# Second layer of a two-layer block: score matmuls on two row groups, FFN and attention output in one PSUM sum one tile behind, weighting on GpSimd

## The edit

- Scores: the 48 rows of the queries are loaded twice, at partitions 0 and 64, and the key quarters 0 and 2 lie at partitions 0 to 47, 1 and 3 at 64 to 111. The two matmuls of a half take one row group each. The last quarter has a place of its own in `kst` and its read no longer waits for layer 0's use of `xqf`.
- FFN: all of it is done for the tile before. One turn computes the 512 hidden rows into one bank, with the bias as four matmuls of one row, and ScalarE applies ReLU to 512 columns at once. The FFN's output and the attention output are summed in one bank in one turn and added to x by one VectorE instruction. The fourth turn ("none") is empty; it only keeps the rotation of the banks. In tile 0 all four turns are empty, and tile 15's FFN comes after the loop.
- Joining the halves: the differences to the row's minimum are made on GpSimd from two subtractions and a minimum with zero instead of from a reduction on VectorE.
- Weighting: ScalarE copies the transposed factors out of PSUM, and GpSimd multiplies them with v; only for the last tile VectorE does it as before.

```diff
@@ -25,13 +25,15 @@
 
 
 NS, BUFS = 2, 4
-OTHERS = {14: "A", 20: "C", 26: "B", 32: "D"}
+OTHERS = {10: "hidden", 16: "replicate", 23: "output", 29: "none"}
 HALVES = [(h, s) for s in range(NS) for h in range(H1)]
 NC = len(HALVES)
 TURNS = list(HALVES)
 for _p in sorted(OTHERS):
     TURNS.insert(_p, OTHERS[_p])
 AT = {v: k for k, v in OTHERS.items()}
+BANK = {v: 2 * (k % BUFS) for k, v in OTHERS.items()}
+GROUP = (0, 64)
 
 EARLY = 8
 EXPERTS, FF = 8, 512
...
@@ -124,9 +126,10 @@
         vT = sb("vT", [P, S])
         rem = sb("rem", [P, 2, 2, P])
         parts = sb("parts", [P, 2, 3, 2, P], BF16)
-        kst = sb("kst", [ROWS, 3, H1, QUART], BF16)
+        kst = sb("kst", [P, NS, H1, QUART], BF16)
         fT = sb("fT", [P, 6, NS * H1])
         frep = sb("frep", [P, P])
+        frT = sb("frT", [P, P])
         lnm = sb("lnm", [P, T, NS * H1])
         lz = sb("lz", [P, T, NS * H1])
         optT = sb("optT", [P, P])
@@ -140,11 +143,10 @@
         prod = yTs[:, 1]
         xsc = sp[:, 1].rearrange("p (u t k) c -> p u t k c", u=2, k=2)
 
-        kst3 = xqf[:].rearrange("p a b -> p (a b)").bitcast(BF16).rearrange("p (h n) -> p h n", h=H1)
         qst = xnT[:, 0:S].bitcast(BF16).rearrange("p (h n) -> p h n", n=P)[:, 0:H1, :]
         w1e = xkT[:, 0:FF]
         w2e = xkT[:, FF:2 * FF].rearrange("p (f c) -> p f c", f=FC)
-        hT = xkT[:, 2 * FF:3 * FF].rearrange("p (f c) -> p f c", f=FC)
+        hT = xkT[:, 2 * FF:3 * FF]
 
         scr_k = nc.dram_tensor("scr_k", [3, P, S], BF16, kind="Internal").ap()
         scr_q = nc.dram_tensor("scr_q", [len(PAIRS), P, S], BF16, kind="Internal").ap()
...
@@ -261,19 +263,20 @@
                     sp_.dma_start(scr_q[a:a + n, :, tok(t)].rearrange("j p n -> p j n"),
                                   parts[:, u, i:i + 1, 0, :].broadcast_to([P, n, P])).then_inc(scr_w[u], 16)
 
-            def read_keys(q, dst, signal):
+            def read_keys(q, signal):
 
                 for u in (0, 1):
                     sp_.wait_ge(scr_w[u], (q * (TQ // 2) + TQ // 2) * 64)
                 src = scr_k.rearrange("j (d h) n -> (j d) h n", h=H1)
+                r = GROUP[q % 2]
                 for a, n in ((0, 3), (3, 2), (5, 1)):
-                    sp_.dma_start(dst[a * D1:(a + n) * D1], src[0:n * D1, :, bass.ds(q * QUART, QUART)]
-                                  ).then_inc(signal, 16)
-
-            with sp_.Fori(0, NQ - 1) as q:
+                    sp_.dma_start(kst[r + a * D1:r + (a + n) * D1, q // 2],
+                                  src[0:n * D1, :, q * QUART:(q + 1) * QUART]).then_inc(signal, 16)
+
+            for q in range(NQ - 1):
                 for j in range(TQ):
                     write_parts(q * TQ + j, j % 2)
-                read_keys(q, kst[:, bass.ds(q, 1)].rearrange("p a h n -> p (a h) n"), kst_in[0])
+                read_keys(q, kst_in[0])
             write_parts(T - 4, 0)
 
 
@@ -283,7 +286,8 @@
 
             def read_q(t, g):
                 hs = slice(g * 8, g * 8 + 8)
-                sp_.dma_start(qst[0:ROWS, hs, :], qsrc[:, hs, tok(t)]).then_inc(q_in[g], 16)
+                for r in GROUP:
+                    sp_.dma_start(qst[r:r + ROWS, hs, :], qsrc[:, hs, tok(t)]).then_inc(q_in[g], 16)
 
 
             sp_.wait_ge(scr_w[0], (T // 2 - 1) * 64)
@@ -296,15 +300,13 @@
             sp_.wait_ge(gate_step, 4)
             e = sp_.value_load(gidx[0:1, 0:1], min_val=0, max_val=EXPERTS - 1)
             sp_.dma_start(w1e, W1[bass.ds(e, 1)].rearrange("e c f -> (e c) f")).then_inc(exp_in, 16)
-            sp_.dma_start(c1T[:], b1[bass.ds(e, 1), :].rearrange("e (p f) -> p (e f)", f=FC)).then_inc(exp_in, 16)
+            sp_.dma_start(c1r[:], b1[bass.ds(e, 1), :]).then_inc(exp_in, 16)
             write_parts(T - 1, 1)
             sp_.dma_start(w2e, W2[bass.ds(e, 1)].rearrange("e (p f) c -> p (e f) c", f=FC)).then_inc(exp_in, 16)
             sp_.dma_start(outb[:, 1, :], b2[bass.ds(e, 1), :].broadcast_to([P, C])).then_inc(exp_in, 16)
 
 
-            sp_.wait_ge(q_done, T)
-            sp_.wait_ge(ffx_ready, T)
-            read_keys(NQ - 1, kst3[0:ROWS], kst_in[3])
+            read_keys(NQ - 1, kst_in[3])
             ov = out.rearrange("a (t p) d -> (a t) p d", p=P)
             with sp_.Fori(1, T) as t:
 
@@ -436,13 +438,16 @@
 
                 m = lnm[:, bass.ds(t, 1), :].rearrange("p a (h s) -> p (a h) s", s=NS)
                 z = lz[:, bass.ds(t, 1), :].rearrange("p a (h s) -> p (a h) s", s=NS)
-                d, e, w = (fT[:, k, :].rearrange("p (h s) -> p h s", s=NS) for k in range(1, 4))
+                e, w = (fT[:, k, :].rearrange("p (h s) -> p h s", s=NS) for k in range(2, 4))
                 n = t * 5
 
                 pool.wait_ge(l_slots, (t + 1) * NC)
-                pool.wait_ge(mn_ready, t + 1)
-                pool.tensor_tensor(d, fT[:, 0, 0:H1].unsqueeze(2).broadcast_to([P, H1, NS]), m,
-                                   ALU.subtract).then_inc(comb, 1)
+                g = fT[:, 0, :].rearrange("p (h s) -> p h s", s=NS)
+                pool.tensor_tensor(g[:, :, 0], m[:, :, 1], m[:, :, 0], ALU.subtract).then_inc(mn_ready, 1)
+                pool.tensor_tensor(g[:, :, 1], m[:, :, 0], m[:, :, 1], ALU.subtract).then_inc(mn_ready, 1)
+                pool.wait_ge(mn_ready, t * 2 + 2)
+                pool.tensor_tensor(fT[:, 4, 0:1], fT[:, 0, 0:1], cst[:, 3:4], ALU.add)
+                pool.tensor_scalar(fT[:, 1, :], fT[:, 0, :], 0.0, None, ALU.min).then_inc(comb, 1)
 
                 pool.wait_ge(comb_e, t + 1)
                 pool.tensor_tensor(w, z, e, ALU.mult).then_inc(comb, 1)
@@ -457,7 +462,10 @@
                 pool.tensor_tensor(frep[:].rearrange("p (d h) -> p d h", d=D1),
                                    fT[:, 4:5, 0:H1].broadcast_to([P, D1, H1]),
                                    fT[:, 5:6, 0:H1].broadcast_to([P, D1, H1]), ALU.mult).then_inc(comb, 1)
-
+                if not last:
+
+                    pool.wait_ge(ft_ready, t + 1)
+                    pool.tensor_tensor(optT[:], vT[:, tok(t)], frT[:], ALU.mult).then_inc(opt_ready, 1)
 
             pool.wait_ge(exp_in, 64)
             pool.tensor_tensor(outb[:, 2, :], outb[:, 0, :], outb[:, 1, :], ALU.add).then_inc(biased, 1)
@@ -657,16 +665,17 @@
                 act.wait_ge(comb, t * 5 + 1)
                 act.activation(fT[:, 2, :], fT[:, 1, :], ACT.Exp).then_inc(comb_e, 1)
 
-            def hidden(t, g):
-
-                act.wait_ge(h_done, t * 2 + g + 1)
+            def hidden(t):
+
+                act.wait_ge(h_done, t + 1)
                 if later(t):
-                    act.wait_ge(ffn_done, t * 2)
-                b = 2 * (AT["AB"[g]] % BUFS)
-                for n in range(2):
-                    f = 2 * g + n
-                    last = act.activation(hT[:, f, :], ps[:, b, n * P:(n + 1) * P], ACT.Relu, bias=c1T[:, f:f + 1])
-                last.then_inc(h_ready, 1)
+                    act.wait_ge(o_done, t)
+                act.activation(hT, bank(BANK["hidden"]), ACT.Relu).then_inc(h_ready, 1)
+
+            def replicated(t):
+
+                act.wait_ge(f_done, t + 1)
+                copy(frT[:], ps[:, BANK["replicate"], 0:P], ft_ready)
 
             def attend(t, lagged, start=0):
                 for p, turn in enumerate(TURNS):
@@ -676,13 +685,16 @@
                         exp_half(t, turn, 2 * (p % BUFS))
                     if lagged and p == 3:
                         combine_exp(t - 1)
-                    if turn in ("A", "B"):
-                        hidden(t, "AB".index(turn))
+                    if lagged and turn == "hidden":
+                        hidden(t - 1)
+                    if lagged and turn == "replicate":
+                        replicated(t - 1)
 
             attend(0, False, EARLY)
             with act.Fori(1, T) as t:
                 attend(t, True)
             combine_exp(T - 1)
+            hidden(T - 1)
 
 
         @block.vector
@@ -964,37 +976,19 @@
 
             tiles(dve, step, 2)
 
-            def row_maxima(t):
-
-                dve.wait_ge(l_max, (t + 1) * NC)
-                if later(t):
-                    dve.wait_ge(comb, t * 5)
-                dve.tensor_reduce(fT[:, 0, 0:H1], lnm[:, bass.ds(t, 1), :].rearrange("p a (h s) -> p (a h) s", s=NS),
-                                  AX.X, ALU.min).then_inc(mn_ready, 1)
-
             def weigh(t):
 
                 dve.wait_ge(f_done, t + 1)
-                if later(t):
-                    dve.wait_ge(o_done, t)
-                dve.tensor_tensor(optT[:], vT[:, tok(t)], ps[:, 2 * (AT["A"] % BUFS) + 1, 0:P], ALU.mult
+                dve.wait_ge(o_done, t)
+                dve.tensor_tensor(optT[:], vT[:, tok(t)], ps[:, BANK["replicate"], 0:P], ALU.mult
                                   ).then_inc(opt_ready, 1)
 
             def finish(t):
 
                 dve.wait_ge(o_done, t + 1)
-                dve.wait_ge(ffn_added, (t + 1) * 2)
+                dve.wait_ge(biased, 2)
```

(124 more changed lines are left out.)

## The program it belongs to

```python
h, scale = 16, 1.0 / math.sqrt(d // 16)
x_proj = (x @ w_in.T + b_in).reshape(b, l, h, -1)
q, k, v = jnp.split(x_proj, 3, axis=-1)
att = jnp.einsum('blhd,bmhd->blmh', q, k) * scale
att = jax.nn.softmax(att, axis=2)
opt = jnp.einsum('blmh,blhd->blhd', att, v).reshape(b, l, d)   # v of the query's own row
attn = opt @ w_out.T + b_out
...
hid = jax.nn.relu(jnp.einsum('bnh,bhf->bnf', x, w1) + c1[:, None, :])   # 128 -> 512
ffn = jnp.einsum('bnf,bfh->bnh', hid, w2) + c2[:, None, :]              # 512 -> 128
x = x + attn + ffn        # attn and ffn of the normalised x
```

## The kernel as it stood

| | us |
|---|---|
| time, median of 3 (lowest, highest) | 907.75 (907.06, 908.54) |
| profiled execution, span | 907.1 |
| TensorE busy in the span | 813.0 |
| VectorE busy in the span | 818.4 |
| ScalarE busy in the span | 795.6 |
| GpSimd busy in the span | 185.9 |

### Profiler output for the unedited kernel

One profiled execution on the slowest core, in us unless ns is written; L12 is line 12 of the kernel. 1 busy time (PEld: TensorE's weight loads), 2 busy tenths in 40 slices (PEclk: granted clock), 3 DMA queues, 4 the chain that ended last, 5 costly groups with the idle time before them and its releaser, 6 DMA issues.

```text
span 907.1 us, 13693 instructions
## 1 busy us (share of the span) xinstructions
PE 813.0 (90%) x3255; PEld 344.4 (38%) x3255; DVE 818.4 (90%) x1161; ACT 795.6 (88%) x1868; POOL 185.9 (20%) x243
## 2 busy tenths in 40 slices
PE   5667999999976899999999999999999999999996
PEld 4556788778852222213122222212213122222212
DVE  6764999999986799999999999999999999999996
ACT  3883788777875799999999999999999999999996
POOL 4412554455442010110101101010110101101010
PEclk9997999999995555555555555555555555555555
DMA  6000113131314000000000000000000000000000
GB/s 169 1 1 1 28 27 48 26 61 26 48 35 84 8 5 12 0 12 7 4 12 0 12 7 4 7 4 12 0 12 7 4 12 0 12 7 4 12 0 6
DMA packets 45391, 16.69 MB, mean 18 GB/s; under 512 B 35383, under 2 KB 44988, under 8 KB 45244
## 3 DMA queue, kind: packets, MB, share of 16 engines
q1 hardware_dynamic: 45372, 16.47, 8.7%
HBM read 10.70 MB, written 5.77 MB: 18 GB/s over the span
## 4 chain that ended last, share of the span: by engine, by line
ACT 38%; issue 26%; PE 24%; DVE 7%; DMA 2%; SPq 1%; ACTq 1%; POOL 1%; DVEq 0%; POOLq 0%
ACT ps L578 24%; PE ps L1205 9%; ACT sp L560 9%; DVE lnm L855 5%; PE ps L1305 2%; PE ps L1182 2%; PE ps L1165 2%; PE ps L1153 2%; PE ps L1296 2%; PE ps L1289 1%; DMA xqf<-scr_k 1%; ACT pTs L475 1%; PE ps L1134 1%; ACT xkT L668 1%; PE ps L1197 1%
## 5 line engine op out<-in xcount | busy, mean ns | idle before, releaser
L855 DVE TENSOR_REDUCE lnm<-ps 128x1024 f32 (+1 forms) x512 | 587.1, 1214 | 29.1 <-PE ps L1205 24.9
L578 ACT ACTIVATE ps<-ps,lnm 128x1024 f32<-128x1024 f32 x512 | 556.9, 1088 | 26.3 <-DVE lnm L855 24.0
L1205 PE MATMUL ps<-kst,xnT 48*128 48x512 bf16 x768 | 411.4, 614 | 33.4 <-ACT ps L578 7.7
L1205 PEld LDWEIGHTS ps<-kst,xnT 48*128 48x128 bf16 x768 | 64.4, 108 | 390.9 <-ACT ps L578 347.6
L1205 PE MATMUL ps<-xqf,xnT 48*128 48x512 bf16 x256 | 161.3, 630 | 0.0
L444 POOL TENSOR_TENSOR fT<-fT,lnm 128x32 f32<-128x32 f32 x16 | 3.9, 246 | 490.0 <-ACT ps L578 490.0
L560 ACT ACTIVATE sp<-sp,z 128x128 f32<-128x128 f32 x256 | 99.0, 395 | 1.9 <-DVE z L834 1.7
L578 ACT ACTIVATION_READ_ACCUMULATOR ps<-ps,lnm (+1 forms) x512 | 99.5, 194 | 0.0
L405 POOL TENSOR_TENSOR sp<-sp,z 128x512 f32<-128x512 f32 x64 | 65.3, 1041 | 115.5 <-DVE z L843 115.5
L560 ACT ACTIVATION_READ_ACCUMULATOR sp<-sp,z 128x1 f32 x256 | 49.7, 194 | 0.0
L1134 PE MATMUL ps<-xqf,wqT 128*128 (+1 forms) x256 | 35.5, 296 | 10.8 <-POOL win L374 10.4
(11 more groups left out here) (160 smaller groups left out, 723.2 us busy)
## 6 DMA issues: line engine op xcount, KB each, us to landing
xnT<-scr_q SPq DMA_DIRECT2D x32, 96.0 KB, 2.2
scr_k<-parts SPq DMA_DIRECT2D x16, 96.0 KB, 1.9
scr_q<-parts SPq DMA_DIRECT2D x16, 96.0 KB, 1.9
kst<-scr_k SPq DMA_DIRECT2D x3, 384.0 KB
xs<-in_L_attn_x SPq DMA_DIRECT2D x4, 256.0 KB, 3.1
biasm<-in_alibi SPq DMA_DIRECT2D x1, 1024.0 KB, 5.6
scr_q<-parts SPq DMA_DIRECT2D x16, 64.0 KB, 1.7
out<-x SPq DMA_DIRECT2D x16, 64.0 KB, 1.6
```

Of the source, the lines that this page charges most:

```text
L578: act.activation(bank(b, 2), bank(b, 2), ACT.Exp, bias=col(lnm), accum_out=col(lz)).then_inc(l_slots, 1)
L855: dve.tensor_reduce(lnm[:, bass.ds(t, 1), i:i + 1].rearrange("p a b -> p (a b)"), bank(b, 2), AX.X, ALU.max, negate=True).then_inc(l_max, 1)
L1205: last = pe.matmul(ps[:, b + n, :], qst[0:ROWS, h, :], rhs, start=True, stop=True)
```

## Measured

Slower: a run takes 6.7% more time than it did.

The changed kernel takes 969.0 us (median of 4, 968.5 to 970.3), the kernel before, run beside it, 908.1 us (907.1 to 909.2): 6.7% slower, ratio 1.067, 95% interval 1.0655 to 1.0685. The forecast was 892.5 us.

What follows compares the result with a forecast made beforehand. Three engines nearly full, in step, over four pairs of banks in the second layer were taken as the bound. Tile 36.2 + 0.1 + 1.0 + 0.4 = 37.7 us, with tile 0 and tail about 15 us less: 892.5 us, range 884 to 900.

Steps and rivals of the forecast that it cites:

- The step that failed: Second layer, hidden turn: eight matmuls in one piece of about 2.3 us, with a ScalarE bubble of 0.3 to 0.5 us behind.
- The term of 0.4 us: Second layer, per tile: the ScalarE bubble behind the hidden turn, put at 0.4 us of the tile's 37.7 us.
- a mere help: Second layer: score matmuls side by side shorten TensorE's pair and the way from free bank to maximum; no full gain expected.
- the wait for the last keys: Tile 0 of the second layer: its wait of 5 us stays, while one more us goes there without FFN.
- ScalarE's savings: Second layer, per tile: one hidden activation of 512 columns and one copy of 0.36 us, 1.0 instead of 1.44 us.
- The tail: The kernel's end: grows by an estimated 0.8 us, with more small steps on GpSimd.
- The way to the slower side: Row groups not overlapping and a hidden-turn bubble of 1.5 us or more per tile: about 912 us; chance of slower 0.03.
- The sum itself: Whole kernel: tile 0.95 us less, 14 us over 15 tiles, tile 0 one us, tail 0.8 us more: about 15 us less.

## Looking back

### Why the prediction was wrong

The main cause: the hidden turn (TensorE's work for all 512 hidden rows of a tile) now holds TensorE for 6.1 us in one piece, that is without a pair of score matmuls in between, while the banks already filled feed ScalarE for only 3.2 us of it. ScalarE waits 4.4 us per tile there, VectorE 5.0 us. The four one-row bias matmuls per tile do that: without them the kernel took 906.3 us instead of 969.0, and with the bias on ScalarE, where it had been, also 906.3 us, against 908.1 us of the kernel before.

- **The step that failed.** The prediction put the eight matmuls of the hidden turn at about 2.3 us and the wait behind them at 0.3 to 0.5 us. It had read a timeline row of four records in 1.16 us as four matmuls. It was two: each fp32 matmul leaves two records, about 0.54 us together. Eight would be 4.3 us by that, and they were 6.1. The term of 0.4 us measured 4.4 us, and with it 60 us of the result. The kernel before had already shown the two records: its groups by line, from 480 to 880 us, have 84 of them for these matmuls, beside 42 activations that each read the 128 columns of one matmul:

```profile
L1296 PE MATMUL ps<-xn1T,xkT 128*128 x84 | 24.0, 440 | 0.0
```

- **What the order cost.** One-row and 128-row matmuls alternate, and at every change the weight load starts 0.22 us late: 0.76 us each instead of 0.54. With the same eight matmuls in two blocks the turn took 4.3 us and the kernel 940.6 us. So the alternation costs 28 us, and the four extra matmuls 34 us. In two blocks the bias also went to a bank of its own and the sums did not accumulate; that these differences cost nothing is argued, not tested. By the Trainium skill, TensorEngine Tiling (Array Packing), Key Properties, a change of tiling mode drains TensorE. If matmuls of one row and of 128 rows are in different modes, which no run shows, the trace agrees, with 0.22 us at each change.
- **The output turn was left out of the sum.** The FFN's output and the attention output, joined into one piece of 2.4 us, make ScalarE wait 1.27 us per tile. The kernel with the bias on ScalarE (906.3 us) is still 20 us slower than the one with row groups alone (886.0 us), and with the output cut into two turns 10.5 of these came back (895.8 us). What is left per tile, 0.5 us, fits the wait of 0.34 us that remains there and the 0.14 us by which the copy of the factors stretches a step; no run took these out.
- **Length, not total.** With the hidden matmuls unchanged but spread over two turns the kernel took 954.2 us. One rule fits the kernels with row groups and the new order: ScalarE waits for the length of the piece less 1.1 us less its own work in the turn. Pieces of 6.1, 4.3, 3.05, 2.4, 2.2 and 1.6 us give 4.4 (the piece it was read from), 2.6, 1.6, 1.3, 0.5 and 0.5 us; measured were 4.4, 2.5, 1.6, 1.3, 0.6 and 0.3. With the bias on ScalarE, 1.13 us of its own work behind the piece of 2.2 us, it gives no wait, and none was there.
- **What was right, and what was too small.** The row groups do overlap: a pair of score matmuls of 48 rows takes 0.61 us instead of 1.03. By the Trainium skill, TensorEngine Tiling (Array Packing), Theoretical Speedup, a contraction of at most 64 rows allows up to twofold; the trace agrees, with 1.7. Put alone into the kernel before, together with the earlier read of the last keys, they made it 2.4% faster (886.0 us), where I had seen them as a mere help. Some 19 us of it are in the 15 tiles, where in the old order, whose pieces are 1.1 to 1.6 us, they end nearly every wait: ScalarE is 99.5% busy. The rest is in tile 0, where the prediction had let the wait for the last keys stay; it now ends 3 us earlier. ScalarE's savings were forecast right or better: the activation of 512 columns took 0.60 us where 0.66 was put, and the copy of the factors stretches a step by about 0.14 us and not by 0.36.
- **The tail** was put at 0.8 us more and grew by 5.6 us, because all of the last tile's FFN matmuls now stand behind the loop.
- **The way to the slower side was named but priced too low:** a wait of 1.5 us and 912 us, with a chance of 3%. It rested on the same misread row, and it also asked that the row groups do not overlap; they did, and it came out slower all the same.
- **The sum itself** was rounded in its own favour: 38.6 less 37.7 us is 0.9 us per tile and not 0.95, and 13.5 + 1 - 0.8 us is about 14 us and not 15. Beside the 60 us that counts for nothing.

From run to run: the row groups with the earlier read of the keys -22 us (886.0 us), all the rest of the change but the bias +20 us (906.3 us), the bias by matmul +63 us (969.0 us).

### What to carry to other kernels

In a pipeline that several engines pass in step, look at the longest uninterrupted piece on the engine that feeds it, and compare it with what the buffers in flight hold; less busy time is worth little if it comes with longer pieces, as here, where all three engines worked less and the kernel took 61 us more. Before a count of records is used as a count of instructions, divide a group's count by the number of times the loop issues it. And moving a bias from an activation to matmuls of its own is not free: it cost 63 us here, while four activations with a bias (1.13 us) in place of one without (0.60 us) cost nothing, because the extra 0.5 us fell into a wait that stood there anyway.

### What the runs showed of the hardware

- A one-row fp32 matmul of 128 columns takes as long as one with 128 rows: 0.54 us each in a block of their own at the granted clock of 0.50, 1.2 GHz, with weight loads of 321 and 327 ns. By the Trainium skill, TensorE: Matmul & The Clock Gate, Step-by-step: what each phase is for, the row count does not matter to a weight load; the trace agrees.
- A change between the one-row and the 128-row form costs 0.22 us before the weight load, 0.76 us a matmul where they alternate.
- One activation of 512 columns takes 0.60 us, four of 128 columns with a bias in a row 1.13 us, though each is shown with 0.37 us.
- With the row groups TensorE's busy share in layer 1 fell from 94% to 64% (500 to 600 us), and its granted clock stayed at 0.50.
